# RWKV-7 recurrence ahead of attention and experts: channel sums as float32r products in two parts, and rows normalised ahead of the masks

**Profile.** The page is one execution under the profiler, slowest core; times in us unless marked ns, Lnnn a source line. Parts: engine busy times, 40 slices in busy tenths (PEclk is TensorE's granted clock), DMA queues, the critical chain, the costliest instruction groups (busy, mean ns, idle before and its releaser), DMA issues. The chain is left out here.

```text
span 2456.2 us, 68642 instructions
## 1 busy us (share of the span) xinstructions
PE 2324.6 (95%) x27552; PEld 1675.2 (68%) x27552; DVE 1810.2 (74%) x3617; ACT 1304.1 (53%) x1987; POOL 401.7 (16%) x632
## 2 busy tenths in 40 slices
PE   6999999999999986899999999999999999999998
PEld 4888888888888872233333333333369999999998
DVE  6777777777777745888988889888757575666665
ACT  3443444434444421466766666766775655556564
POOL 1111122222111113021101111011350000000000
PEclk9999999999999995899999999999999999999999
DMA  2010001110011002121211112010220101010100
GB/s 83 16 32 24 24 24 26 30 29 24 24 28 28 20 20 57 33 81 36 58 31 53 42 30 66 27 49 10 74 82 22 41 23 42 22 43 21 43 23 29
DMA packets 144243, 90.22 MB, mean 37 GB/s; under 512 B 74688, under 2 KB 136768, under 8 KB 143872
## 3 DMA queue, kind: packets, MB, share of 16 engines
q1 hardware_dynamic: 141008, 79.88, 11.8%
q0 software_dynamic: 1840, 6.03, 0.8%
q10 hardware_dynamic: 1152, 0.79, 0.1%
HBM read 56.98 MB, written 29.36 MB: 35 GB/s over the span
## 5 line engine op out<-in xcount | busy, mean ns | idle before, releaser
L1458 DVE TENSOR_REDUCE a_mx<-ps 128x1 f32<-128x512 f32 (+3 forms) x1152 | 689.1, 655 | 111.8 <-PE ps L1291 56.3
L1434 ACT ACTIVATE a_pt<-ps 128x1024 f32<-128x1024 f32 (+3 forms) x640 | 539.9, 896 | 314.0 <-PE ps L1309 313.7
L1330 PE MATMUL ps<-a_pt,a_v_st 128*32 128x512 f32 (+3 forms) x2560 | 305.0, 549 | 1.1 <-POOL a_pt L1244 1.0
L2076 DVE TENSOR_TENSOR e_h_lo<-v_all,e_h_hi 128x512 fp32r<-128x512 f32 x208 | 144.9, 702 | 175.0 <-ACT e_h_hi L1923 163.9
L1244 POOL TENSOR_SCALAR_AFFINE_SELECT a_pt<-a_pt 128x256 f32<-128x256 f32 x256 | 102.7, 407 | 696.1 <-ACT a_pt L1434 693.7
L1309 PE MATMUL ps<-arena 64*128 64x512 bf16 (+7 forms) x1280 | 199.2, 356 | 18.1 <-ACT a_pt L1434 9.2
L1286 PE MATMUL ps<-arena 64*128 64x512 bf16 (+3 forms) x640 | 199.3, 369 | 17.2 <-DMA arena<-q_scratch 11.0
L1309 PE MATMUL ps<-a_qa,a_ka 64*128 64x512 bf16 (+7 forms) x1280 | 186.2, 349 | 15.9 <-ACT a_pt L1434 10.7
L1286 PE MATMUL ps<-a_ka,a_qa 64*128 64x512 bf16 (+3 forms) x640 | 185.8, 349 | 2.4 <-DVE a_mx L1458 1.1
L1921 ACT ACTIVATE v_all<-ps 128x512 f32<-128x512 f32 x176 | 105.2, 598 | 152.6 <-PE ps L1787 147.0
L1286 PEld LDWEIGHTS ps<-arena 64*128 64x128 bf16 x640 | 58.6, 96 | 163.1 <-DVE a_mx L1458 131.3
(11 more groups left out here) (332 smaller groups left out, 5592.6 us busy)
## 6 DMA issues: line engine op xcount, KB each, us to landing
v_all<-o_scratch SPq DMA_DIRECT2D x256, 32.0 KB
o_scratch<-a_o_sb SPq DMA_DIRECT2D x31, 256.0 KB, 2.5
q_scratch<-r_q_part SPq DMA_DIRECT2D x192, 32.0 KB, 1.5
k_scratch<-r_k_part SPq DMA_DIRECT2D x192, 32.0 KB, 1.5
a_ka<-k_scratch SPq DMA_DIRECT2D x192, 32.0 KB, 1.8
a_qa<-q_scratch SPq DMA_DIRECT2D x192, 32.0 KB, 1.9
arena<-k_scratch SPq DMA_DIRECT2D x180, 32.0 KB, 1.9
arena<-q_scratch SPq DMA_DIRECT2D x180, 32.0 KB, 1.8
```

What stands on the lines that cost most here:

```text
L1330: last = mm(po[32 * h:32 * h + 32, off:512], v_st[b][:, j, h, :], pt[h // 2][g % 2][:, h % 2, off:512], start=(j == 0), stop=(j == 4 * qc ...
L1434: nc.scalar.activation(pt[x][g % 2][:, :, off:512], sc[x][:, :, off:512], ACT.Exp).then_inc(s_p[x], 1)
L1458: ve.tensor_reduce(mx[:, place_of(h0):place_of(h0) + heads, qt, kc], pm[:, k % RING, 0:heads * width].rearrange("p (h w) -> p h w", h=head ...
L2076: ve.tensor_tensor(lo[dst][:, o:o + 2, :], tmp[m % 2][:, :, :], hi[dst][:, o:o + 2, :], ALU.subtract).then_inc(s_lo.sem, s_lo.up())
```

**Old kernel.**

| | before |
|---|---|
| median of three runs | 2457.06 us |
| profiled execution, own time | 2457.91 us |
| its span in the profile | 2456.2 us |
| busy over the span: TensorE, VectorE, ScalarE, GpSimd | 95%, 74%, 53%, 16% |
| one turn of the recurrent phase (510.4 to 566.6 us) | 56.20 us |
| busy in that turn: TensorE, VectorE, ScalarE, GpSimd | 53.81, 41.74, 23.59, 11.27 us |
| granted TensorE clock in that turn | 1.00 |

**Reference program.**

```python
kk = kk / jnp.maximum(jnp.linalg.norm(kk, axis=-1, keepdims=True), 1e-12)     # "n": 64 channels
q = _rms(heads(wq), qn_w)                                                   # "qs": 16 channels
k = _rms(heads(wk), kn_w)                                                   # "ks": 16 channels
var = y.var(-1, keepdims=True)                                              # "y": 64 channels
y = y + jnp.sum(r4 * k4 * r_k, axis=-1, keepdims=True) * v4                 # "b": 64 channels
x = x + s * g            # s: the RWKV-7 layer, g: silu of attention and experts
```

**Change tried.** Each of the five sums becomes two float32r products of all 512 columns: ScalarE writes a rounded copy ("upper") of the summand, for three of the sums by squaring or evaluating the same source a second time, GpSimd subtracts it from the float32 value ("lower"), and TensorE multiplies both by a float32r matrix of ones into one bank. The two buffers are shared by all five sums. GpSimd's other work is reordered around these subtractions, and its last quarter of the transposed base waits for the mix of g and no longer for the base of the inverse. The roots of the row statistics are taken by ScalarE at the end of the previous front, and VectorE normalises the rows before the eight masks and not between them. In the second chunk of a turn one group of TensorE products, of `am` by `v_st`, is issued before the wait for the state.

```diff
         s_tok = sb("s_tok", [128, B, C])
+        upper, lower = sb("upper", FM, F32R), sb("lower", FM, F32R)
+        squares = {"y": ysq, "n": sq, "q": hsq["q"], "k": hsq["k"], "b": rk}
+        ones = {n: sb(n, [128, 128], F32R) for n in ("ones64", "ones16")}
...
                 "V": sig("dve_took", sum(w == "V" for _, w in JOBS))}
-        s_kk, s_sq, s_cs, s_exp, s_rk, s_feat = (sig(n, 1) for n in (
-            "kk", "kk_squared", "log_decay", "decays", "r_times_k", "features"))
+        s_kk, s_cs, s_exp, s_rk, s_feat = (sig(n, 1) for n in (
+            "kk", "log_decay", "decays", "r_times_k", "features"))
         s_adec, s_scaled = sig("a_r_decayed", 1), sig("qk_scaled", 2)
-        s_xsq, s_h, s_hsq, s_cut = sig("xn_squared", 1), sig("h", 1), sig("qk_squared", 2), sig("parts", 2)
+        s_xsq, s_h, s_cut = sig("xn_squared", 1), sig("h", 1), sig("parts", 2)
+        FRONT_SQUARES = "nqkb"
+        s_upper, s_lower = sig("upper_squares", len(FRONT_SQUARES)), sig("lower_squares", len(FRONT_SQUARES))
+        s_yupper, s_ylower = sig("y_upper", 1), sig("y_lower", 1)
+        square_no = {n: i + 1 for i, n in enumerate(FRONT_SQUARES)}
         s_am, s_amsb = sig("products", PAIRS), sig("products_kept", PAIRS)
...
             "chunk_g", "chunk_g_kept", "chunk_u", "chunk_u_kept", "state_gain", "state", "chunk_y", "chunk_y_kept"))
-        s_ysq, s_gvar, s_gstd, s_yg, s_out, s_outsb = (sig(n, 1) for n in (
-            "y_squared", "y_var", "y_std", "y_gated", "s_out", "s_out_kept"))
+        s_gvar, s_gstd, s_yg, s_out, s_outsb = (sig(n, 1) for n in (
+            "y_var", "y_std", "y_gated", "s_out", "s_out_kept"))
         s_store = sig("s_stored", 1, 32)
...
-                def per_half(name, ones, src):
+                def block_sums(name, parts, of):
...
                     free(name)
-                    for h in range(2):
-                        last = mm(ps[:, job_no[name] % F, COLS * h:COLS * h + COLS], ones, src[:, h, :], start=True, stop=True)
+                    pe.wait_ge(s_lower.sem, s_lower.at(t, square_no[parts]))
+                    for i, part in enumerate((upper, lower)):
+                        last = mm(bank(name), ones[of][:, :], part[:, :, :].rearrange("p h c -> p (h c)"), start=(i == 0), stop=(i == 1))
                     last.then_inc(s_job.sem, s_job.up())
...
                 project("v", two(w_in["W_v"]), two(mixed["v"]))
-                pe.wait_ge(s_sq.sem, s_sq.at(t, 1))
-                per_half("n", ones64, sq)
+                block_sums("n", "n", "ones64")
                 yield 7
...
                 yield 10
-                pe.wait_ge(s_hsq.sem, s_hsq.at(t, 1))
-                per_half("qs", const("ones16"), hsq["q"])
+                block_sums("qs", "q", "ones16")
                 yield 11
...
                 yield 13
-                pe.wait_ge(s_hsq.sem, s_hsq.at(t, 2))
-                per_half("ks", const("ones16"), hsq["k"])
+                block_sums("ks", "k", "ones16")
                 yield 14
...
                 project("g2", [w_up["g2"]], [tg[:, :]])
-                pe.wait_ge(s_rk.sem, s_rk.at(t, 1))
-                per_half("b", ones64, rk)
+                block_sums("b", "b", "ones64")
                 yield 18
...
-                pe.wait_ge(s_ysq.sem, s_ysq.at(t, 1))
-                for h in range(2):
-                    last = mm(ps[:, 7, COLS * h:COLS * h + COLS], ones64, ysq[:, h, :], start=True, stop=True)
+                pe.wait_ge(s_ylower.sem, s_ylower.at(t, 1))
+                for i, part in enumerate((upper, lower)):
+                    last = mm(ps[:, 7, :], ones["ones64"][:, :], part[:, :, :].rearrange("p h c -> p (h c)"), start=(i == 0), stop=(i == 1))
                 last.then_inc(s_gvar.sem, s_gvar.up())
...
                     into(4, prod(3), vv, True)
+                    if c:
+                        pe.wait_ge(back_step.sem, back_step.at(t, 2))
+                        into(6, prod(5), vv, True)
                     pe.wait_ge(s_state.sem, s_state.at(t, c) if c else s_state.at(t, NCH, back=1))
...
                         pe.wait_ge(s_invsb.sem, s_invsb.at(t, LEVELS - 1))
-                    into(6, prod(5), vv, True)
+                        into(6, prod(5), vv, True)
                     give_way()
...
         def _(pool):
-            for q in (s_base, base_step):
+            for q in (s_base, base_step, s_ylower):
                 q.open(pool)
...
                     pool.wait_ge(s_amsb.sem, s_amsb.at(t, n * i + n))
-                    if i == 3:
-                        pool.wait_ge(s_first.sem, s_first.at(t, 2))
+                    if i == 3 and t < NT - 1:
+                        pool.wait_ge(s_mix.sem, s_mix.at(t, HALVES))
                     gp.tensor_tensor(invT[:, p, :], am[:, p, 0, :], const("low0t").unsqueeze(1).to_broadcast([128, n, 64]),
...
-            def cut_parts(t):
-                for i, n in enumerate("qk"):
...
-            cut_parts(FIRST)
+            def cut_square(n, t, high_done, low_done):
...
+                pool.wait_ge(*high_done)
+                gp.tensor_tensor(lower[:, :, :], squares[n][:, :, :], upper[:, :, :], ALU.subtract).then_inc(low_done, 1)
...
+            def cut_y(t):
+                cut_square("y", t, (s_yupper.sem, s_yupper.at(t, 1)), s_ylower.sem)
...
+            def front(t):
...
+                for n in FRONT_SQUARES:
+                    if n == "b":
+                        cut_parts(t, "q")
+                    cut_square(n, t, (s_upper.sem, s_upper.at(t, square_no[n])), s_lower.sem)
+                cut_parts(t, "k")
...
+            def cut_parts(t, n):
...
+                i = "qk".index(n)
+                hi, mid, lo = (part[n][:, k, :, :] for k in range(3))
+                pool.wait_ge(s_scaled.sem, s_scaled.at(t, i + 1))
+                if t is not FIRST:
+                    pool.wait_ge(s_parts.sem, s_parts.at(t, 1, back=1))
+                gp.tensor_copy(hi, raw[n][:, :, :]).then_inc(cut_step.sem, 1)
+                pool.wait_ge(cut_step.sem, cut_step.at(t, 3 * i + 1))
+                gp.tensor_tensor(raw[n][:, :, :], raw[n][:, :, :], hi, ALU.subtract).then_inc(cut_step.sem, 1)
+                pool.wait_ge(cut_step.sem, cut_step.at(t, 3 * i + 2))
+                gp.tensor_copy(mid, raw[n][:, :, :]).then_inc(cut_step.sem, 1)
+                pool.wait_ge(cut_step.sem, cut_step.at(t, 3 * i + 3))
+                gp.tensor_tensor(lo, raw[n][:, :, :], mid, ALU.subtract).then_inc(s_cut.sem, 1)
...
+            front(FIRST)
             for t in range(NT):
+                if t:
+                    cut_y(t - 1)
                 transposed_base(t)
                 if t < NT - 1:
-                    cut_parts(t)
+                    front(t)
+            cut_y(NT - 1)
...
         def _(act):
-            back_signals, tail_signals = (s_gsb, s_usb, s_ysb), (s_ysq, s_lngn, s_gstd, s_outsb)
+            back_signals, tail_signals = (s_gsb, s_usb, s_ysb), (s_yupper, s_lngn, s_gstd, s_outsb)
             for q in back_signals + tail_signals:
...
-            def front(t):
-                def ready(name):
-                    act.wait_ge(s_job.sem, s_job.at(t, job_no[name] + 1))
...
-                if t is FIRST:
-                    nc.scalar.preload_act_table_set(LOG_SET)
+            def row_roots(t):
...
                 act.wait_ge(s_var.sem, s_var.at(t, 1))
...
                 f(rstd[:, :], std[:, :], ACT.Exp, scale=-0.5).then_inc(s_std.sem, 1)
...
+            def front(t):
+                def ready(name):
+                    act.wait_ge(s_job.sem, s_job.at(t, job_no[name] + 1))
...
+                if t is FIRST:
+                    nc.scalar.preload_act_table_set(LOG_SET)
+                    row_roots(t)
                 yield 0
...
                 act.wait_ge(s_kk.sem, s_kk.at(t, 1))
-                f(sq[:, :, :], kk[:, :, :], ACT.Square).then_inc(s_sq.sem, 1)
+                f(sq[:, :, :], kk[:, :, :], ACT.Square)
+                f(upper[:, :, :], kk[:, :, :], ACT.Square).then_inc(s_upper.sem, 1)
                 nc.scalar.preload_act_table_set(LOG_SET)
...
                     ready("a" + n)
-                    f(hsq[n][:, :, :], halves(bank("a" + n)), ACT.Square).then_inc(s_hsq.sem, 1)
+                    f(hsq[n][:, :, :], halves(bank("a" + n)), ACT.Square)
+                    if n == "q":
+                        f(upper[:, :, :], halves(bank("aq")), ACT.Square).then_inc(s_upper.sem, 1)
                     if t is not FIRST:
...
                 f(hsq["q"][:, :, :], hsq["q"][:, :, :], ACT.Exp, scale=-0.5).then_inc(s_rqk.sem, 1)
+                f(upper[:, :, :], hsq["k"][:, :, :], ACT.Copy).then_inc(s_upper.sem, 1)
                 yield 11
...
                 f(hsq["k"][:, :, :], hsq["k"][:, :, :], ACT.Exp, scale=-0.5).then_inc(s_rqk.sem, 1)
+                act.wait_ge(s_rk.sem, s_rk.at(t, 1))
+                f(upper[:, :, :], rk[:, :, :], ACT.Copy).then_inc(s_upper.sem, 1)
                 for k in range(14, 18):
```

(19 more changed lines are left out.)

**Predicted.** TensorE, busy 53.81 of a 56.20 us turn, gains only between its ties to other engines: 0.3 + 0.45 + 0.5 - 0.2 = 1.05 us a turn, 16 us over fifteen turns, less 3: 13 us, giving 2444 us, between 2416 and 2463.

**Effect.** New time over old: 1.0051, so slower.

| | before | after |
|---|---|---|
| median | 2457.06 us (9 runs, 2451.52 to 2463.15) | 2468.0 us (9 runs, 2464.85 to 2476.57) |
| ratio to before, 95% interval | | 1.0051 [1.0037, 1.0065] |
| span of the profiled execution | 2456.2 us | 2468.2 us |
| first product of the attention stage, in the trace | 944.39 us | 957.75 us |

The difference is made before attention begins: it starts 13.4 us later in the trace, and from there to the end the kernel before takes 1511.8 us and the changed one 1510.5 us.

The account below looks back on a forecast made before the run.

Parts of the forecast that it names:

- the strongest way to the other side: GpSimd's last base step, behind the mix of g, holds back the inverse's first level over 1 us a turn: 2462 us.
- the y subtraction: GpSimd subtraction ahead of its last base step, named with the mix of g in a delay of over 1 us a turn.
- the two moves of order: Group ahead of the state wait fills a 0.50 us gap, 0.45 us a turn; rows normalised before the masks, 0.5 us.
- the first front and the last tail: Start and end of the recurrent phase, where each added pass stands in the chain: 3 us lost.
- work taken from TensorE would mostly be lost: Five sums save 2.2 us of TensorE a turn, mostly lost to waits; 0.3 us a turn kept.
- the n sum: VectorE already waits 2.46 us there for ScalarE's roots; the added square moves them 0.6 us later.
- the q sum: Stands where TensorE waits for VectorE, so its saving is lost; each sum was estimated to save 0.45 us.
- the k sum: The one sum whose saving was counted as kept: 0.3 us a turn.
- GpSimd's effect on VectorE: GpSimd's new passes slow some of VectorE's operations: 0.2 us a turn against.

**Why the prediction was wrong.**

It forecast 2444 us, faster by 13 us, and the kernel takes 2468 us, slower by 11 us.

**The main cause is a wait that the sum left out.** GpSimd's last step of the transposed base now waits for VectorE's mix of g, and VectorE's `zz`, the masked product of the first level of the inverse, waits for that step. The prediction named this as the strongest way to the other side and gave it 2462 us; but in the sum that step had no cost. In the changed kernel VectorE waits there up to 1.2 us in each of 15 turns, 17.5 us in all. With the old wait put back in the changed kernel it takes 2459 us, 1.0008 of before where the whole change is 1.0051, so by the timings 9 to 11 us of the loss are this line; in single traces attention starts only 5.4 us earlier. Put alone into the kernel before, the line costs 15.7 us (ratio 1.0064 [1.0043, 1.0084]). The rows before would have shown it:

```profile
553.78 0.78 POOL L580 TENSOR_TENSOR r_invT<-r_invT,cst 128x128 f32<-128x128 f32 x1
...
554.29 0.96 DVE L811 SCALAR_TENSOR_TENSOR r_xg<-r_dx,vec,xn_all 128x256 f32<-128x256 f32 x2
...
555.17 0.68 DVE L949 TENSOR_TENSOR r_zz<-r_ps,cst 128x512 f32<-128x512 f32 x1
```

The step ran beside VectorE's work and ended at 554.56 us, the mix at 555.25, and `zz` began right behind at 555.17; two GpSimd operations of 0.46 us each and their handovers, moved behind the mix, can only come on top. The prediction also gave the y subtraction a part in it. It has none: GpSimd is idle for 2.25 us before the step, and with no float32r subtraction in the program VectorE's wait is the same 17.5 us.

**From 13 us faster to 12.5 us slower (the ratio 1.0051).** Of the 25 us between, by the ratios, 10.6 are this wait. About 9.6 are the two moves of order: rows normalised ahead of the masks, and one group of products ahead of the wait for the state. They were entered with 14.3 us and give 4.7 beside the float32r sums (ratios 1.0027 without them and 1.0008 with them). About 5.1 are the sums themselves, entered with 1.5 us of loss (0.3 kept and 0.2 lost a turn, 3 us in the first front and the last tail), where alone they cost 6.6. Each of these has an interval of 3 to 5 us to either side.

**That work taken from TensorE would mostly be lost was right; the amount was too large.** Estimated were 2.2 us of TensorE's time a turn. With the sums alone in float32r it is busy for 1.3 us less a turn (730.80 against 749.54 us in 14 turns), and the turn is 55.50 us against 55.45. At the n sum the second square moves ScalarE's roots back by 0.5 us, and VectorE's wait for them grows from 2.46 to 2.98 us; at the q sum TensorE waits 0.67 us for `zz`, which VectorE writes late because one of its products just ahead runs beside GpSimd's subtraction (0.83 us, 0.41 us alone). The 0.3 us that the prediction kept from the k sum were not seen in the turn as a whole.

**The two moves of order were sized right for themselves, and not for the kernel they stand in.** Expected were 0.95 us a turn. Alone in the kernel before they make the turn 54.49 us, 0.96 less, and the kernel 10 us faster (ratio 0.996 [0.9946, 0.9975]). Beside the float32r sums they give 0.22 us a turn (55.50 to 55.28 us), and in the traces attention starts no sooner for them (951.85 and 952.34 us). Adding up savings read from the gaps of the kernel before was the mistake, as the sums move these gaps. TensorE's wait for the state is 7.5 us in 826 us before and 1.0 us with the sums alone, so little is left for the moved group. And the masks start later: 2.57 us behind their first product (554.68 and 557.25 us) and not 1.10 (544.92 and 546.02). Of this 0.73 us are the normalised rows, which now stand ahead of them, and up to 0.85 us a copy of VectorE (`r_p_end`) that now meets GpSimd. Before:

```profile
543.55 0.24 DVE L912 COPY r_p_end<-r_xw 128x4 f32<-128x4 f32 x2
```

and after:

```profile
553.48 1.22 POOL L620 TENSOR_TENSOR r_k_part<-r_k_raw,r_k_part 128x512 bf16<-128x512 f32 x1
...
553.71 1.09 DVE L956 COPY r_p_end<-r_xw 128x4 f32<-128x4 f32 x2
```

Beside the sums the moves take TensorE's waits for the state, the masked products and the features from 13.0 to 9.2 us in the 826 us, while stalls without a releaser grow (below).

**GpSimd's effect on VectorE was under-sized.** The prediction took 0.2 us off a turn for it; VectorE is busy for 2.24 us more a turn. How much of that reaches the length of the turn was not measured by itself. The two operations that scale k, min, median and max in ns, before

```profile
L902 DVE SCALAR_TENSOR_TENSOR r_k_raw<-r_k_raw,vec,r_k_sq x32: 477/483/1370, 42.8 to 871.7; 128x256 f32<-128x256 f32 x32
```

and after

```profile
L946 DVE SCALAR_TENSOR_TENSOR r_k_raw<-r_k_raw,vec,r_k_sq x32: 472/1320/1491, 47.3 to 883.9; 128x256 f32<-128x256 f32 x32
```

have gone from 483 to 1320 ns: the cut of q and the subtraction of b now run on GpSimd at that time. In the Trainium skill, page "SBUF — State Buffer", section "SBUF: two separate sides", the port pair of VectorE and GpSimd is called "an exclusive lock, not a bandwidth split", and a VectorE operation with two SBUF inputs is among those that take it. The trace agrees: one such operation began at 38.59 us, 0.08 us behind the start of a GpSimd subtraction of 1.29 us, and took 1.49 us, to the end of the subtraction at 39.80 us and 0.28 us more, where the same operation just before took 0.43 us.

```profile
37.91 0.43 DVE L934 TENSOR_TENSOR r_bT<-r_av,r_xa 128x256 f32<-128x256 f32 x1
...
38.51 1.29 POOL L594 TENSOR_TENSOR r_lower<-r_q_sq,r_upper 128x512 fp32r<-128x512 f32 x1 [8.46 <-ACT r_upper L714]
38.59 1.49 DVE L934 TENSOR_TENSOR r_bT<-r_av,r_xa 128x256 f32<-128x256 f32 x1
```

**The first front was too cheap in the sum.** The prediction put 3 us on the first front and the last tail. In the trace the second transposition comes 5.6 us later, and the tail takes 2.4 us more (from the last transposition to attention 115.1 us before and 117.4 us after). In the first front no other strand covers the chain of copy, subtraction and product. TensorE's waits for GpSimd from 16 to 54 us, after (us in total, times, longest):

```profile
PE r_ps L333 <- POOL r_lower L594: 6.1, 2, 3.6
```

and the clock falls with the waiting. The changed kernel from 20 us on; the columns are window, length, busy us (instructions) of TensorE, its weight loads, VectorE, ScalarE and GpSimd, granted clock, DMA share and GB/s:

```profile
20.00:38.00 18.00, 16.26 (x74) 11.99 (x72) 12.28 (x27) 9.85 (x20) 1.27 (x1) 1.00 0.00 0
38.00:50.50 12.50, 6.98 (x44) 4.32 (x46) 7.83 (x16) 7.26 (x15) 8.10 (x8) 0.59 0.04 10
```

The granted clock is 1.00 (2.4 GHz) up to 38 us, while TensorE is busy for 16.26 of 18 us, and 0.59 in the mean over the next 12.5 us, most of them at the lower level of 1.2 GHz, with waits of 2.58 and 3.57 us in them. In the trace of the kernel before the clock is 1.00 from 38 to 54 us, with TensorE busy for 12.47 of 16 us; after the change it is 0.68 there, with 9.44 us busy. With float32 sums in this front alone attention starts 4.4 us earlier, and 4.7 us earlier where the old wait is back too. The timings do not settle how much of it a median execution keeps: one pair shows no gain (ratios 1.0051 and 1.0059), the other 4 us (1.0008 and 0.999).

**What stays open.** The parts measured alone, the new wait, the float32r sums and the two moves of order, add up to +15.7 + 6.6 - 10 = 12 us, and the whole is 11 to 13 us, which fits within intervals of 3 to 5 us to either side. This agreement is partly luck, for the wait costs less beside the other parts (9 to 11 us) and the moves give less. In the turns the parts do not add up: 0.86 + 0.05 - 0.96 us gives -0.05 us, and the changed kernel has +0.39 us. A part of that is stalls of TensorE in the middle of a group of like products, with nothing to wait for, such as this in the changed kernel:

```profile
270.31 0.28 PE L508 MATMUL r_ps<-r_am,r_u_sb 64*64 64x64 f32 x3
272.39 0.62 PE L508 MATMUL r_ps<-r_am,r_u_sb 64*64 64x64 f32 x13 [1.80 <-issue]
```

From 54 to 925 us such stalls over 0.4 us add up to 7.0 us in the changed kernel, 2.1 before, 11.1 with the wait put back, 12.2 with float32 sums in the first front as well, and 3.2 with the sums alone. What makes them was not tried.

**What to carry to other kernels.**

Before a helper engine's step is moved behind another engine's operation, ask who waits for that step: here it left a place where it ran unseen beside that operation, and stood in the chain of every turn. Slowing each other a little (0.26 us on VectorE's difference `dx` ahead of the mixes) was cheaper than standing in line (1.17 us). A saving read from a gap holds for the kernel it was read in: the two moves of order gave 0.96 us a turn alone and 0.22 us beside the sums. And an engine with 95% of busy time may still not set the length of a turn: 1.3 us less work for TensorE left the turn within 0.05 us, while closing two of its waits of 0.5 us each shortened it by 0.96 us.

**What the runs showed of the hardware.**

A VectorE operation of 128x256 elements with two SBUF operands that began while a GpSimd operation ran ended 0.28 us behind the end of that operation, whatever it takes alone (0.42 us), in the four cases read here (40.08 and 39.80 us, 596.43 and 596.15, 605.63 and 605.35 in the changed kernel, 537.58 and 537.30 before): the pair of k scalings went from 0.88 us to 2.68 us in the turns where GpSimd cut and subtracted beside them. A two-part float32r sum over 512 columns took TensorE 0.82 us from its first start to its last end (0.58 and 0.40 us, overlapping) where the float32 sum over the same columns took 1.03 us. And TensorE's products can stall for 0.5 to 2.1 us in the middle of a group. In the changed kernel, in one part of the phase, the number of products of the group still to come falls by four every two turns (13 at 272.39 us, 9 at 385.13, 5 at 497.11), as if at equal distances in the program; later turns show 29 at 662.61 and 25 at 775.15 in another group. With the old wait put back the same series stands there, 9 at 381.40, 5 at 492.47 and 1 at 603.39 us.
